# Row sums of the exponentials in PSUM, two score banks seeded by ScalarE, and a new order of calls

## What was changed

Three things change together. First, the row sums of the exponentials are no longer written to `denom` in SBUF but into the score bank itself, on the first column of the block that was just read. The reciprocal reads them there, from all four banks. For that the four banks are one tensor of four banks now. New waits come with it: the exponentials of graph 1 wait until the reciprocal of graph 0 is done, and whoever fills the score banks for the next unit waits for both reciprocals. Second, bank 2 is now seeded by ScalarE as bank 3 is, and `score_mask` skips it. Third, the lists of calls of TensorE, ScalarE, VectorE and GpSimd are reordered, in the steps and at both ends.

```diff
-SEEDED = range(3, 4)
+SEEDED = range(2, 4)
+IN_PSUM = (0, 1)
-        scores = [ctx.enter_context(nc.psum_tensor(f"scores{g}", [P, 512], F32)) for g in range(GROUPS)]
+        score_banks = ctx.enter_context(nc.psum_tensor("scores", [P, GROUPS, 512], F32))
+        scores = [score_banks[:, g, :] for g in range(GROUPS)]
...
+        def sum_of(u, b, c, g):
+
+            if b in IN_PSUM:
+                at = (c * NB + b) * P
+                return scores[g][:, at:at + 1]
+            return denom[u % 2][:, b, c * GROUPS + g:c * GROUPS + g + 1]
+
+        def sums_of(u, b):
+            if b in IN_PSUM:
+                return score_banks[:].rearrange("p g (c b k) -> p c g b k", c=FC, b=NB)[:, :, :, b, 0]
+            return denom[u % 2][:, b, :].rearrange("p (c g) -> p c g", c=FC)
...
             def score_mask(u):
                 if u == 0:
                     pe.wait_ge(masks_ready, 1)
+                else:
+                    for b in IN_PSUM:
+                        pe.wait_ge(inv_ready[b], u)
...
             def exps(u, b, g):
                 if b == 0:
                     act.wait_ge(max_ready[g], u + 1)
+                elif IN_PSUM:
+                    act.wait_ge(inv_ready[0], u + 1)
...
-                                                accum_out=denom[s][:, b, h:h + 1])
+                                                accum_out=sum_of(u, b, c, g))
...
             def seed_scores(u, g):
                 act.wait_ge(exp_done[g], NB * u)
+                for b in IN_PSUM:
+                    act.wait_ge(inv_ready[b], u)
...
             def invert(u, b):
-                nc.vector.reciprocal(inv_denom[u % 2][:, b, :], denom[u % 2][:, b, :]).then_inc(inv_ready[b], 1)
+                nc.vector.reciprocal(inv_denom[u % 2][:, b, :].rearrange("p (c g) -> p c g", c=FC), sums_of(u, b)
+                                     ).then_inc(inv_ready[b], 1)
...
# ScalarE's step(u), the part with the seeds, as an example of the new order
+                if is_unit(u, "B"): save_k(u)
+                if is_unit(u, "B"): save_v(u)
+                if is_unit(u, "B"): seed_scores(u, 3)
                 if is_unit(u - 1, "B"): exps(u - 1, 1, 1)
...
+                if is_unit(u, "B"): seed_scores(u, 2)
                 if is_unit(u, "A"): save_k(u)
                 if is_unit(u, "A"): seed_scores(u, 3)
...
+                if is_unit(u, "B"): save_q(u)
+                if is_unit(u, "A"): seed_scores(u, 2)
                 if is_unit(u + 1, "B"): input_hi(u + 1)
```

More of the change, by code:

```diff
@@ L475, in tail_product @@
                 pe.wait_ge(exp_done[tail_bank[key]], NB * (last_unit + 1))
+                for b in IN_PSUM:
+                    pe.wait_ge(inv_ready[b], last_unit + 1)
                 pe.wait_ge(resid_ready[s], units[u][1] + 1 + (part if s == "C" else 0))
@@ L558, in _ @@
             score(0, 0)
+            score(0, 1)
             score(0, 2)
-            score(0, 1)
             score(0, 3)
             project(1, 1, "k")
+            project_v(0)
             project(1, 0, "q")
-            project_v(0)
             probs_transpose(0, 0)
+            probs_transpose(0, 1)
             score_mask(1)
-            probs_transpose(0, 1)
+            probs_transpose(0, 3)
             score(1, 0)
@@ L572, in _ @@
             probs_transpose(0, 2)
-            probs_transpose(0, 3)
+            fold_bias()
             values(0)
@@ L576, in _ @@
             output(0)
+            project_v(2)
             project_v(1)
             project(2, 1, "k")
-            fold_bias()
             score_mask(2)
             probs_transpose(1, 1)
+            probs_transpose(1, 3)
             score(2, 0)
+            score(2, 1)
             score(2, 2)
-            score(2, 1)
             score(2, 3)
             probs_transpose(1, 0)
-            probs_transpose(1, 3)
             probs_transpose(1, 2)
             values(1)
-            project_v(2)
@@ L600, in step @@
                 if is_unit(u, "B"): project_v(u)
                 if is_unit(u - 2, "B"): output(u - 2)
+                if is_unit(u, "A"): project(u, 1, "k")
+                if is_unit(u, "B"): project(u, 0, "q")
+                if is_unit(u - 1, "A"): probs_transpose(u - 1, 0)
+                if is_unit(u - 1, "B"): probs_transpose(u - 1, 0)
+                if is_unit(u - 3, "B"): convolve(u - 3)
+                if is_unit(u - 1, "B"): probs_transpose(u - 1, 1)
                 if is_unit(u + 1, "B"): transpose_input(u + 1)
+                if is_unit(u - 1, "A"): probs_transpose(u - 1, 3)
@@ L603, in step @@
+                if is_unit(u, "B"): score_mask(u)
                 if is_unit(u, "A"): score_mask(u)
-                if is_unit(u - 1, "B"): probs_transpose(u - 1, 0)
-                if is_unit(u - 1, "A"): probs_transpose(u - 1, 0)
-                if is_unit(u - 1, "B"): probs_transpose(u - 1, 1)
                 if is_unit(u, "A"): score(u, 0)
-                if is_unit(u, "B"): score_mask(u)
+                if is_unit(u, "A"): score(u, 1)
+                if is_unit(u - 1, "A"): probs_transpose(u - 1, 1)
@@ L609, in step @@
                 if is_unit(u, "B"): score(u, 0)
-                if is_unit(u, "A"): score(u, 1)
-                if is_unit(u, "B"): score(u, 1)
                 if is_unit(u, "B"): score(u, 2)
                 if is_unit(u, "A"): score(u, 2)
+                if is_unit(u, "B"): score(u, 1)
                 if is_unit(u, "B"): score(u, 3)
+                if is_unit(u, "A"): score(u, 3)
+                if is_unit(u - 1, "B"): probs_transpose(u - 1, 2)
                 if is_unit(u - 1, "A"): probs_transpose(u - 1, 2)
-                if is_unit(u - 1, "A"): probs_transpose(u - 1, 1)
@@ L617, in step @@
-                if is_unit(u, "A"): score(u, 3)
-                if is_unit(u - 1, "A"): probs_transpose(u - 1, 3)
                 if is_unit(u - 1, "B"): probs_transpose(u - 1, 3)
+                if is_unit(u - 2, "B"): mix(u - 2)
                 if is_unit(u - 1, "A"): values(u - 1)
-                if is_unit(u - 1, "B"): probs_transpose(u - 1, 2)
-                if is_unit(u - 2, "B"): mix(u - 2)
                 if is_unit(u, "A"): project_v(u)
                 if is_unit(u + 1, "A"): project(u + 1, 0, "q")
-                if is_unit(u - 3, "B"): convolve(u - 3)
@@ L648, in _ @@
             output(last_unit - 2)
+            project(last_unit, 1, "k")
             project(last_unit, 0, "q")
-            project(last_unit, 1, "k")
+            probs_transpose(last_unit - 1, 1)
             score_mask(last_unit)
-            probs_transpose(last_unit - 1, 1)
+            probs_transpose(last_unit - 1, 3)
             probs_transpose(last_unit - 1, 0)
@@ L658, in _ @@
             score(last_unit, 3)
-            probs_transpose(last_unit - 1, 3)
             values(last_unit - 1)
             mix(last_unit - 2)
+            pool_product(last_unit - 4)
             output(last_unit - 1)
             convolve(last_unit - 2)
+            project_v(last_unit)
+            probs_transpose(last_unit, 0)
+            mix(last_unit - 1)
             probs_transpose(last_unit, 1)
+            values(last_unit)
+            convolve(last_unit - 1)
             keep_warm(1)
-            probs_transpose(last_unit, 0)
-            pool_product(last_unit - 4)
-            keep_warm(1)
[L669 to L678, removed]
+            output(last_unit)
+            probs_transpose(last_unit, 3)
+            probs_transpose(last_unit, 2)
+            pool_product(last_unit - 2)
+            values(last_unit, 1)
+            output(last_unit, 1)
+            pool_product(last_unit - 1)
+            mix(last_unit)
+            convolve(last_unit)
+            mix(last_unit, 1)
+            keep_warm(1)
+            convolve(last_unit, 1)
             keep_warm(2)
-            mix(last_unit)
             keep_warm(2)
-            convolve(last_unit)
-            pool_product(last_unit - 1)
-            mix(last_unit, 1)
+            pool_product(last_unit)
+            pool_product(last_unit, 1)
             keep_warm(2)
-            convolve(last_unit, 1)
             keep_warm(5)
-            pool_product(last_unit)
             keep_warm(1)
-            pool_product(last_unit, 1)
         @block.sync
@@ L851, in _ @@
             split_weights(2, 3)
+            input_hi(1)
             save_q(0)
             save_k(0)
-            input_hi(1)
             split_weights(3, 4)
+            exps(0, 0, 2)
+            exps(0, 0, 1)
             exps(0, 0, 0)
             exps(0, 0, 3)
-            exps(0, 0, 1)
-            exps(0, 0, 2)
+            save_k(1)
+            exps(0, 1, 2)
+            exps(0, 1, 1)
+            exps(0, 1, 0)
             exps(0, 1, 3)
-            exps(0, 1, 1)
-            exps(0, 1, 2)
@@ L863, in _ @@
-            exps(0, 1, 0)
-            save_k(1)
             save_q(1)
+            save_v(0)
+            seed_scores(1, 2)
             seed_scores(1, 3)
-            save_v(0)
```

(206 more changed lines are left out.)

167 lines of the change are left out of this document (51 added, 116 removed).

## The computation

```python
x = LN(x + L0(x))   # attention, 8 heads, masked by adj, then o + LN(o) * gamma + beta
x = LN(x + L1(x))   # attention, 8 heads, q/k/v with biases, (1 - adj) * -1e9
x = LN(x + L2(x))   # norm_adj @ (x @ weight) + bias
x = LN(x + L3(x))   # max over nodes of relu(A + (C - A)), adj as both weights

# the part that the change touches, per graph and head:
scores = q @ k.T / sqrt(32) + mask
attn   = exp(scores - max) / sum(exp(scores - max))
out    = attn @ v
```

## The kernel as it stood

| | before |
|---|---|
| median of 3 runs | 226.77 us (226.59 to 226.84) |
| span of the profiled execution, slowest core | 224.8 us |
| spans of the 8 cores | 223.7 to 224.8 us |
| TensorE busy | 213.4 us, 95% |
| ScalarE busy | 191.1 us, 85% |
| VectorE busy | 185.3 us, 82% |
| GpSimd busy | 145.8 us, 65% |

### One profiled run, no edit

How to read it: one execution, slowest core, us unless ns; L and a number is a source line. 1 busy time by engine, 2 the same in 40 slices (tenths; PEclk the granted TensorE clock), 3 DMA queues, 4 the chain that set the end, 5 groups by cost and what they waited for, 6 DMA issues and landing times.

```text
span 224.8 us, 6525 instructions; the slowest of 8 cores (223.7 to 224.8 us)
## 1 busy us (share of the span) xinstructions
PE 213.4 (95%) x2335; PEld 181.6 (81%) x2335; DVE 185.3 (82%) x501; ACT 191.1 (85%) x724; POOL 145.8 (65%) x162
## 2 busy tenths in 40 slices
PE   6897999999999999999999999999999999989991
PEld 2595988987897999898988899799988889868740
DVE  1452697887999598879989989999999999889995
ACT  4579999999999999799989999899969889977211
POOL 3037773665678368759478648957674757869742
PEclk9999999999999999999999999999999999999998
DMA  6991521010101010010100100010000000010112
GB/s 128 311 284 63 100 89 51 0 46 5 50 1 47 3 49 3 3 47 3 50 0 4 48 3 0 3 47 4 0 4 37 13 0 3 1 51 0 50 48 93
DMA packets 5072, 9.80 MB, mean 44 GB/s; under 512 B 560, under 2 KB 944, under 8 KB 5040
## 3 DMA queue, kind: packets, MB, share of 16 engines
q1 hardware_dynamic: 5040, 9.38, 14.4%
HBM read 7.28 MB, written 2.10 MB: 42 GB/s over the span
## 4 chain that ended last, share of the span: by engine, by line
PE 59%; ACT 15%; POOL 8%; DVE 7%; issue 5%; DMA 3%; SPq 1%; POOLq 0%; DVEq 0%
PE ring L380 13%; PE ring L433 10%; ACT probs L794 9%; PE ring L458 9%; PE scores L423 7%; PE ring L396 6%; PE ring L446 5%; POOL probs L1426 4%; PE scores L409 3%; PE ring L520 3%; DMA adj<-in_adj 3%; ACT pT L808 3%; PE ring L361 1%; DVE neg_max L1058 1%; PE scores L483 1%
## 5 line engine op out<-in xcount | busy, mean ns | idle before, releaser
L1426 POOL TENSOR_TENSOR probs<-probs,inv_denom 128x512 f32<-128x512 f32 x64 | 65.7, 1045 | 50.0 <-DVE inv_denom L1064 49.8
L794 ACT ACTIVATE probs<-scores,neg_max 128x128 f32<-128x128 f32 x256 | 94.9, 444 | 1.6 <-DVE neg_max L1058 1.6
L794 ACT ACTIVATION_READ_ACCUMULATOR probs<-scores,neg_max 128x1 f32 x256 | 72.1, 282 | 0.0
L1058 DVE TENSOR_REDUCE neg_max<-scores 128x4 f32<-128x512 f32 x64 | 40.7, 683 | 8.1 <-PE scores L423 7.9
L808 ACT COPY pT<-ring 128x512 f32<-128x512 f32 x64 | 37.2, 648 | 8.6 <-PE ring L433 8.6
L433 PE MATMUL ring<-ident,probs 128*128 128x128 f32 x256 | 35.2, 277 | 1.7 <-POOL probs L1426 1.6
L433 PEld LDWEIGHTS ring<-ident,probs 128*128 128x128 f32 x256 | 28.2, 140 | 6.3 <-issue 2.5
L423 PEld LDWEIGHTS scores<-kT,qT 32*128 32x128 f32 x512 | 16.7, 186 | 4.9 <-issue 4.7
L423 PE MATMUL scores<-kT,qT 32*128 32x128 f32 x512 | 19.8, 284 | 0.2 <-ACT kT L779 0.2
L446 PE MATMUL ring<-pT,v 128*32 128x128 f32 x512 | 19.3, 279 | 0.2 <-ACT pT L808 0.2
L446 PEld LDWEIGHTS ring<-pT,v 128*32 128x32 f32 x512 | 11.9, 109 | 5.9 <-ACT pT L808 2.4
(11 more groups left out here) (157 smaller groups left out, 581.9 us busy)
## 6 DMA issues: line engine op xcount, KB each, us to landing
x_turned<-in_x_turned SPq DMA_DIRECT2D x8, 256.0 KB, 3.6
x_in_A<-in_x SPq DMA_DIRECT2D x8, 256.0 KB, 3.2
out<-result SPq DMA_DIRECT2D x7, 256.0 KB, 2.0
stage_A<-in_w_A SPq DMA_DIRECT2D x4, 256.0 KB, 5.7
stage_B<-in_w_B SPq DMA_DIRECT2D x2, 512.0 KB, 9.2
later_rows<-in_later_rows SPq DMA_DIRECT2D x1, 388.0 KB, 10.8
first_rows<-in_first_rows SPq DMA_DIRECT2D x1, 256.0 KB, 7.5
stage_conv<-in_w_conv SPq DMA_DIRECT2D x1, 256.0 KB, 10.8
```

The source lines that it names most:

```text
L794: last = nc.scalar.activation(probs[s][:, b, h, :], scores[g][:, slot * P:(slot + 1) * P], ACT.Exp, bias=neg_max[s][:, g, slot:slot + 1], ...
L1058: nc.vector.tensor_reduce(neg_max[u % 2][:, g, :], scores[g][:].rearrange("p (n k) -> p n k", k=P), AX_X, ALU.max, negate=True).then_inc(m ...
L1426: tt(probs_, probs_, by, ALU.mult).then_inc(probs_ready[b * FC + c], 1)
```

## A guess before measuring

The prediction took TensorE to bound the middle, with ScalarE close behind. From 226.8 us it took off 3.2 us for mask products and added 1.3 us for new waits, giving 224.9 us, range 222.4 to 227.9 us.

## Timing with the edit

The kernel now needs 10.5% more time.

| | before | after |
|---|---|---|
| median, run side by side | 226.81 us | 250.38 us (249.84 to 251.12) |
| ratio of after to before | | 1.105, 95% interval 1.102 to 1.107 |
| span of the profiled execution | 224.8 us | 248.1 us |
| VectorE busy | 185.3 us | 210.1 us |
| TensorE busy | 213.4 us, 95% | 215.1 us, 87% |

The kernel became 10.5% slower. Some runs fall into a slower state with a lower granted clock; the medians in this document are over all runs, the ratios over the others alone.

A forecast was written before the change was run, and what follows sets the result against it.

The forecast's parts named there:

- TensorE bounds the middle; what is taken off it comes off the span: Middle of the kernel: TensorE is full, so time taken off it shortens the span if ScalarE keeps up.
- the 3.2 us of the sum: Middle of the kernel: some 12 of the 15 mask products taken off TensorE lie where it is full, saving 3.2 us.
- ScalarE gets 11 us of copies, and the accumulator reads into PSUM give 10 us back: ScalarE: 15 more mask copies add 11 us; 256 accumulator reads, each 40 ns shorter by assumption, return 10 us.
- The rival: the reads are no shorter, ScalarE runs out, 229 us: ScalarE carries all 11 us, some 6 us hidden, the 3.2 us not earned back: about 229 us; any slowdown over 0.2%: 0.28.
- The new waits and the new order cost 1.3 us: Exponentials of graph 1 and next unit's masks wait for reciprocals; the new order puts other work between, leaving 1.3 us cost.

## Review

### Why the prediction was wrong

The forecast was 224.9 us and the kernel took 250.38 us against 226.81 us, 10.5% slower.

**Main cause.** The new order of calls makes VectorE's calls with all operands in SBUF run at the same time as wide calls of GpSimd, above all its scalings of the probabilities over 128x512 elements. VectorE's call then ends right behind the GpSimd call that it met: `z_A` 0.28 us, the normalisations 0.15 us and `centre_D` 0.02 us behind it, nearly the same each time. After the change 43 calls of VectorE were longer by 31.0 us in sum, and 34 of them overlapped a scaling; before it there were 13, longer by 6.8 us. That is 24.2 us more on VectorE, whose busy time grew by 24.8 us and the kernel by 23.6 us.

The test: the scaling was left out in both kernels, and GpSimd raised a 128x4 tile to a power in its place, which is nearly as long but has no wide operands. The changed kernel then took 229.9 us and the kernel before 227.0 us, so the gap fell from 23.6 to 2.9 us. Some 20.7 us of the loss hang on the scalings' wide operands. The meetings matter because VectorE had little room (22.94 us of 25 busy in 110 to 135 us before). What it loses delays the row maxima, for which the exponentials waited 19.3 us in all after the change and 1.6 us before, and with them what follows.

**TensorE bounds the middle; what is taken off it comes off the span.** True of the kernel before (25.00 us of 25 busy in 60 to 85 us). It did not carry over: after the change TensorE was busy for 22.07 us of 25 in 110 to 135 us. With the power in place of the scalings it had 24.02 us there, and 210.6 us in all against 213.4 us before. That is 2.8 us less, near the 3.2 us of the sum, but the time did not fall. Nor need the 2.8 us all be mask products, since TensorE's busy time moves with the rest of the kernel: it was 217.5 us with the second seed alone in the old order.

**ScalarE gets 11 us of copies, and the accumulator reads into PSUM give 10 us back.** The accumulator reads were right: an exponential with its sum took 0.301 us from one to the next after and 0.345 us before, 44 ns less where 40 were assumed, an estimated 11.3 us over 256. The copies were sized too high. They became shorter, 645 to 654 ns instead of 738 to 760 ns, and the 30 of them took 6.6 us more than the 15 before, not 11 us. ScalarE's busy time rose from 191.1 to 195.4 us, and only to 192.4 us with the power in place of the scalings, so its load did stay about where it was. With the sums put back in SBUF and everything else as changed, the kernel took 258.8 us, 8.4 us more. The Trainium skill, ScalarE: Activation LUTs, section "Step-by-step: what each stage is for", calls PSUM the lower-latency destination of an ACTIVATE. Here only the row sums went there and the probabilities stayed in SBUF; for the sums the trace agrees, with these 44 ns.

**The rival: the reads are no shorter, ScalarE runs out, 229 us.** It did not come to pass, since the reads were shorter. Its own terms, 11 us less 6 us hidden with nothing earned back, add up to 231.8 us and not 229 us. What it describes exists where the reads are not shorter: the old order with a second seed and the sums in SBUF took 232.5 us, with ScalarE busy for 24.39 us of 25 in 110 to 135 us.

**The new waits and the new order cost 1.3 us.** This is the step that failed. It credited the new order with filling the new waits, which it does, but did not ask what else the order moves; for the 1.3 us it gave no working. Filled they are: with the sums in PSUM, one seed and the old order the exponentials waited 12.0 us for the reciprocals and the kernel took 248.0 us; in the new order they waited 0.7 us. The loss came from elsewhere. `z_A`, the residual sum on VectorE, needs GpSimd's `rstd_I`, and in the new list of GpSimd two scalings, ready by then, stand right behind that power. They have started by the time VectorE gets to `z_A`, and on each of the eight cores 14 of the 16 `z_A` were caught. In the kernel before, none of the 16 ran beside a call of GpSimd: at 107 us, for instance, GpSimd had nothing ready behind the power and stood for 2.78 us while `z_A` ran. The prediction counted the waits of the lists and gave VectorE no term at all, with VectorE at 82% busy.

The profile before had the warning in it: 13 of VectorE's calls were already longer there, `x_in_B` up to 1381 ns where its median is 410 ns. All 13 overlapped a wide call of GpSimd, mostly not a scaling but a residual sum or a difference over 128x512 elements.

The Trainium skill, SBUF — State Buffer, section "Who interferes with whom", says that a VectorE instruction with two SBUF inputs contends with a GpSimd instruction that reads SBUF. Of a VectorE instruction in a mode that uses both ports it says that whoever issues first keeps the ports for the whole instruction and the other waits. The trace agrees for wide operands: `z_A` (two wide SBUF inputs) had a median of 1146 ns instead of 482 and `x_in_D` (one wide SBUF input) 1118 ns instead of 408, while `z_C`, which reads one input from PSUM, kept its 0.68 us beside GpSimd's wide calls. It does not agree for small ones. After the change 15 calls of `centred`, with two wide SBUF inputs, started while GpSimd raised a 128x2 tile to a power (0.69 us) and took 433 to 481 ns, no longer than elsewhere. With the power over 128x4 in place of the scalings, `x_in_D` had a median of 411 ns.

What stays open: the last 2.9 us were not isolated. With the power in place of the scalings the new order is already late at its first reciprocal, 18.3 us against 16.2 us on the slowest core. TensorE's granted clock was 0.95 over the first 35 us there and on two other cores, against 1.00 before, and this explains only a part. The five cores at 1.00 had their first reciprocal at 16.6 to 17.2 us, against 15.7 to 16.2 us in the kernel before, and ended at 225.9 to 226.5 us, against 223.7 to 224.8 us. That another order could keep the waits filled and avoid the meetings was not tried.

### What to carry to other kernels

When calls are reordered, look at pairs of engines and not only at waits: which of VectorE's calls with all operands in SBUF will run beside a wide call of GpSimd. Two calls that hang on the same event tend to meet in every unit, here in 14 of 16 cases. In a profile, the shortest and the median duration of the same instruction form show that something holds it back (472 against 1146 ns here); a busy share alone counts it as work. And a new dependency is priced together with the order that makes room for it: the sums in PSUM cost 21 us in the old order (one seed) and gained 8.4 us in the new one (two seeds).

### What was not expected of the hardware

How long GpSimd's call runs is not what holds VectorE back. A scaling over 128x512 elements (1.04 us in the median, after the change) made `z_A` 0.7 us longer. A power over 128x4 elements, nearly as long (1.01 us in the median in the same order of calls), left it at 478 to 486 ns in all 16 cases. Even a VectorE call of one element per partition, `centre_D` (0.21 us), took 0.73 and 1.31 us when it met a scaling and then the wide subtraction behind it:

```profile
129.50 1.96 DVE L1243 SCALAR_TENSOR_TENSOR centre_D<-mean_var_D,pool_relu 128x1 f32<-128x1 f32 x2
```

```profile
129.18 1.04 POOL L1462 TENSOR_TENSOR probs<-probs,inv_denom 128x512 f32<-128x512 f32 x1
130.18 1.27 POOL L1426 TENSOR_TENSOR xT_lo<-x_turned,xT_hi 128x512 fp32r<-128x512 f32 x1
```

An accumulator read into PSUM instead of SBUF shortens the step from one exponential to the next by more than a tenth, 0.344 to 0.301 us in the new order of calls, where the destination of the sums and the waits that come with it were all that differed. All four kernels with the sums in PSUM show 0.300 to 0.301 us and all four others 0.344 or 0.345 us.
